# Cross attention of one batch interleaved with the front of the next batch

**Trace summary.** How to read it: one execution, slowest core, us unless ns; L and a number is a source line. 1 busy time by engine, 2 the same in 40 slices (tenths; PEclk the granted TensorE clock), 3 DMA queues, 4 the chain that set the end, 5 groups by cost and what they waited for, 6 DMA issues and landing times. The chain is left out here.

```text
span 3423.2 us, 41292 instructions
## 1 busy us (share of the span) xinstructions
PE 2837.8 (83%) x12584; PEld 1564.7 (46%) x12584; DVE 1986.4 (58%) x5674; ACT 1200.7 (35%) x3125; POOL 1123.2 (33%) x1100
## 2 busy tenths in 40 slices
PE   7899899898888998998988468788787878787666
PEld 4464564554654645545546234333333334343222
DVE  3564655545635636555456356667676757676654
ACT  2353344333523533443335113223332323233222
POOL 2102001011011020010110126466666666667665
PEclk9999999999999999999999679999999999899888
DMA  4000000000000000000000139799989899999998
GB/s 145 19 2 12 19 12 1 19 12 3 17 12 19 2 12 19 13 1 19 7 1 1 56 119 342 261 347 336 365 326 364 328 366 336 357 341 364 337 377 331
DMA packets 156974, 515.00 MB, mean 150 GB/s; under 512 B 16848, under 2 KB 27088, under 8 KB 156720
## 3 DMA queue, kind: packets, MB, share of 16 engines
q0 software_dynamic: 129024, 469.82, 36.6%
q1 hardware_dynamic: 24192, 36.95, 3.2%
q10 hardware_dynamic: 3504, 5.19, 0.5%
HBM read 504.56 MB, written 7.34 MB: 150 GB/s over the span
## 5 line engine op out<-in xcount | busy, mean ns | idle before, releaser
L1228 PE MATMUL e_ps_out<-e_rows,e_diag 128*128 128x512 f32 x1792 | 890.0, 647 | 286.0 <-ACT e_diag L1408 165.4
L1185 POOL DMA_INDIRECT e_rows<-in_experts,e_idx x896 | 911.6, 1017 | 463.4 <-issue 272.1
L1228 PEld LDWEIGHTS e_ps_out<-e_rows,e_diag 128*128 128x128 f32 x1792 | 363.2, 208 | 764.9 <-issue 641.4
L1346 DVE CUSTOM_DVE_ANT_0 e_rows<-e_rows,xn_all 128x512 f32<-128x512 f32 x896 | 569.4, 690 | 184.2 <-DMA e_rows<-in_experts,e_idx 149.3
L1408 ACT ACTIVATE e_diag<-ident_f,e_weight 128x128 f32<-128x128 f32 x896 | 286.4, 390 | 558.0 <-DVE e_weight L1357 226.4
L832 POOL TENSOR_TENSOR rstd<-var_eps,minus_half 112x2 f32<-112x2 f32 x16 | 11.5, 719 | 1165.9 <-DVE var_eps L518 1165.9
L689 DVE SCALAR_TENSOR_TENSOR ring<-ps_s,mask 112x750 f32<-112x750 f32 x256 | 239.8, 937 | 120.7 <-PE ps_s L447 120.7
L459 PE MATMUL ps_t<-ident,ring 112*125 112x112 f32 x1536 | 244.4, 298 | 32.9 <-ACT prob_t L796 32.9
L796 ACT COPY prob_t<-ps_t 125x336 f32<-125x336 f32 x512 | 200.1, 444 | 197.8 <-PE ps_t L459 197.8
L699 DVE CUSTOM_DVE_ANT_0 ring<-ring,mask_bias 112x750 f32<-112x750 f32 x256 | 240.9, 941 | 47.9 <-DVE ring L689 47.9
L788 ACT ACTIVATE ring<-ring,neg_max 112x750 f32<-112x750 f32 x256 | 237.3, 927 | 53.8 <-DVE neg_max L699 52.7
(11 more groups left out here) (159 smaller groups left out, 3261.9 us busy)
## 6 DMA issues: line engine op xcount, KB each, us to landing
e_rows<-in_experts,e_idx POOLq DMA_INDIRECT x896
ctx_t<-in_ctx_t SPq DMA_DIRECT2D x8, 1500.0 KB, 6.6
e_w_q<-in_ffn_wq SPq DMA_DIRECT2D x16, 256.0 KB
x_in<-in_x SPq DMA_DIRECT2D x8, 448.0 KB, 3.6
x_dram<-x ACTq DMA_DIRECT2D x8, 448.0 KB, 3.2
out<-acc SPq DMA_DIRECT2D x14, 256.0 KB
w_qkv<-in_w_qkv_t SPq DMA_DIRECT2D x1, 3072.0 KB, 21.2
acc<-x_dram SPq DMA_DIRECT2D x1, 3072.0 KB, 11.4
```

What stands on the lines that cost most here:

```text
L1185: pool.indirect_dma_start(rows[:, v % RING, k, :], None, table[:, :], bass.IndirectOffsetOnAxis(ap=idx[:, e:e + 1], axis=0))\
L1228: mm = nc.tensor.matmul(ps_out[t % 2][:], diag[:, HU * (v % ND) + k, :], rows[:, v % RING, k, D:], start=(s == 0 and k == 0), stop=(s == S ...
L1346: last = nc.vector.tensor_tensor_reduce(down, down, xn_all[:, t, :], 1.0, 0.0, ALU.mult, ALU.add, hidden[:, b, k:k + 1])
```

**Starting point.**

| what | value |
| --- | --- |
| profiled execution, its span | 3425.06 us, 3423.2 us |
| TensorE, VectorE, ScalarE, GpSimd busy, share of the span | 83%, 58%, 35%, 33% |
| one batch of the attention, 494.78 to 730.31 us | 235.53 us, TensorE busy 210.70 us, granted clock 0.94 |
| its front, 494.78 to 535.30 us | 40.52 us, TensorE busy 40.19 us, clock 1.00 |
| the end of the front, 535.30 to 546.50 us | 11.20 us, TensorE busy 5.77 us, clock 0.85 |
| end of the middle, 618.00 to 631.48 us | 13.48 us, TensorE busy 9.02 us, clock 0.87 |
| first scores of cross attention, 631.48 to 636.00 us | 4.52 us, TensorE busy 1.52 us, clock 1.00 |
| 16 pairs of cross attention, 631.48 to 716.0 us | 84.5 us |
| after it, 716.00 to 730.31 us | 14.3 us, output projection with its sums |

**Task.**

```python
x = x + self_attention(layernorm(x))      # rotary q, k; causal
x = x + cross_attention(layernorm(x), ctx)
x = x + experts(layernorm(x))

def cross_attention(x, y):                # per batch: q 224 rows, k and v 750 rows, 16 heads
    q, k, v = x @ Wq + bq, y @ Wk + bk, y @ Wv + bv
    att = (q @ k.T) / sqrt(32)            # per head
    att = att * mask - 1e10 * (1 - mask)
    return softmax(att) @ v @ Wo + bo
```

**Patch.** The front of batch b+1 is cut into 32 pieces, which stand in the programs of the engines between the pairs of batch b's cross attention; the front of batch 0 stands ahead of the loop, and the last batch's cross attention stands behind it, alone. To leave two of the four score banks to the front, a pair's scores come in two steps, the first 375 keys of both units and then the last 375; one masking instruction covers one step of both units, and VectorE takes masking and maxima in turn. The ring of score rows has 4 places in place of 6, and units are taken four heads of a tile at a time. The last weighing, the sums and the output projection move among the next batch's hyperbolic scores and self attention units. Two of the eight key groups move to the middle. The square roots of the norms move from ScalarE to GpSimd.

```diff
 # TensorE, cross attention
-for p in range(NU // 2 + 2):
-    if p < NU // 2:
-        cross_scores(p)
-    if p >= 2:
-        cross_weigh(p - 2)
-    if 1 <= p < NU // 2 + 1:
-        for u in (2 * p - 2, 2 * p - 1):
-            cross_turn(u)
+for p in range(NP + 1):
+    if p < NP:
+        cross_scores(b, p, 0)
+    if p >= 2:
+        cross_weigh(b, p - 2)
+    if p < NP:
+        cross_scores(b, p, 1)
+    if following is not None:
+        front(following, 2 * p)
+    if p >= 1:
+        cross_turn(b, 2 * p - 2)
+    if following is not None:
+        front(following, 2 * p + 1)
+    if p >= 1:
+        cross_turn(b, 2 * p - 1)
```

```diff
+def cross_scores(b, p, part):
+    if part == 1 or p >= 1:
+        pe.wait_ge(cs_masked.sem, cs_masked.at(b, 2 * p + part))
+    for i in range(2):
+        t, h = cross_unit(2 * p + i)
+        rows = head_rows_of(h)
+        mm = nc.tensor.matmul(bank[i][0:TT, 0:HC], q_t[rows, h // 4, t * TT:(t + 1) * TT],
+                              k_t[rows, h // 4, part * HC:(part + 1) * HC], start=True, stop=True)
+    mm.then_inc(cs_done.sem, 1)
```

```diff
 # VectorE, cross attention
-for u in range(NU):
-    masked(u)
-    shifted(u)
+if following is not None:
+    dve.wait_ge(x_loaded.sem, x_loaded.at(following, 16))
+    norm(following, x_in, 0)
+queries_out(b)
+for p in range(NP + 1):
+    for part in range(2):
+        if p < NP:
+            masked(b, p, part)
+        if p >= 1:
+            shifted(b, 2 * p - 2 + part)
+    if following is not None:
+        front(following, p)
+def masked(b, p, part):
+    t = cross_unit(2 * p)[0]
+    n = 2 * p % NRING
+    cols = slice(part * HC, (part + 1) * HC)
+    dve.wait_ge(cs_done.sem, cs_done.at(b, 2 * p + part + 1))
+    if 2 * p >= NRING and part == 0:
+        dve.wait_ge(cp_tr.sem, cp_tr.at(b, 2 * (2 * p + 2 - NRING)))
+    nc.vector.scalar_tensor_tensor(ring[:, n:n + 2, cols], ps_s[0][0:TT, :, 0:HC], 1.0 / SQRT_HD,
+                                   spread(mask[:, t, cols], 1, 2), ALU.mult, ALU.mult)\
+        .then_inc(cs_masked.sem, 1)
```

```diff
 # ScalarE, cross attention
-for u in range(NU):
-    cross_exp(u)
-    if u >= 1:
-        cross_turned(u - 1)
-cross_turned(NU - 1)
+for p in range(NP + 1):
+    if p >= 1:
+        for u in (2 * p - 2, 2 * p - 1):
+            cross_exp(b, u)
+            if u >= 1:
+                cross_turned(b, u - 1)
+    if following is not None:
+        front(following, p)
+cross_turned(b, NU - 1)
```

```diff
 # all engines: the loop over the batches
-with pe.Fori(0, B) as b:
-    ...
+for k in range(2 * NP):
+    front(0, k)
+middle(0, None)
+with pe.Fori(0, B - 1) as b:
+    cross(b, b + 1)
+    middle(b + 1, b)
+cross(B - 1, None)
```

More of the change, by code:

```diff
@@ L256, in weight, with next_inputs @@
                 sp.dma_start(dst[:], src.rearrange("(c p) n -> p c n", p=P)).then_inc(loaded, 16)
[L258 to L264, removed]
+            def next_inputs(b):
                 sp.wait_ge(xb_ready.sem, xb_ready.at(b, 1))
@@ new lines, in _ @@
+            weight(w_k, a["wk"], w_k_in)
+            sp.dma_start(ctx_t[:], batch_of(ctx_v, 0)).then_inc(ctx_loaded.sem, 16)
+            for dst, src in ((w_v, "wv"), (w_proj, "w_proj_t"), (w_q, "wq"), (w_o, "wo")):
+                weight(dst, a[src], weights_in)
+            next_inputs(0)
+            with sp.Fori(0, B - 2) as b:
+                store(b)
+                next_inputs(b + 1)
+            store(B - 2)
+            store(B - 1)
+            sp.wait_ge(x2_stored.sem, 16 * (B + 1))
@@ new lines, in qkv @@
+            def qkv(b, j, i):
+                t, part = j // 3, j % 3
+                if i == 0:
+                    pe.wait_ge(in_ready.sem, in_ready.at(b, min(j, 1) + 1))
+                    if j in (2, 3):
+                        pe.wait_ge(rot_parts.sem, rot_parts.at(b, j - 1))
+                    elif j == 4:
+                        pe.wait_ge(vs_ready.sem, vs_ready.at(b, 1))
+                    elif j == 5:
+                        pe.wait_ge(rot_parts.sem, rot_parts.at(b, 3))
+                for kc in (2 * i, 2 * i + 1):
+                    mm = nc.tensor.matmul(bank[2 + j % 2][0:TT, :], act_t[:, kc, t * TT:(t + 1) * TT],
+                                          w_qkv[:, kc, part * D:(part + 1) * D],
+                                          start=(kc == 0), stop=(kc == KC - 1))
+                if i == 1:
+                    mm.then_inc(qkv_done.sem, 1)
@@ new lines, in keys_group @@
+            def keys_group(b, g, i):
+                c, part = g // 2, g % 2
+                if i == 0:
+                    if g == 0:
+                        pe.wait_ge(ctx_loaded.sem, ctx_loaded.at(b, 16))
+                        pe.wait_ge(rot_parts.sem, rot_parts.at(b, 4))
+                    elif g == 1:
+                        pe.wait_ge(vs_ready.sem, vs_ready.at(b, 2))
+                    elif g < 4:
+                        pe.wait_ge(k_ready.sem, k_ready.at(b, g - 1))
+                    elif g == 4:
+                        pe.wait_ge(k_turned.sem, k_turned.at(b, 2))
+                    elif g == 5:
+                        pe.wait_ge(q_turned.sem, q_turned.at(b, 2 * NT))
+                    else:
+                        pe.wait_ge(v_ready.sem, v_ready.at(b, g - 1))
+                for kc in (2 * i, 2 * i + 1):
+                    mm = nc.tensor.matmul(bank[2 + g % 2][:, 0:HC], w_k[:, kc, c * P:(c + 1) * P],
@@ new lines, in turn_qk @@
+            def turn_qk(b, g):
+                t, r = g // 3, g % 3
+                pe.wait_ge(qk_scaled.sem, qk_scaled.at(b, 2 * t + min(r, 1) + 1))
+                if g < 2:
+                    pe.wait_ge(k_ready.sem, k_ready.at(b, g + 3))
+                elif g == 3:
+                    pe.wait_ge(k_turned.sem, k_turned.at(b, 1))
+                else:
+                    pe.wait_ge(q_turned.sem, q_turned.at(b, {2: 1, 4: 2, 5: 3}[g]))
+                for c in range(KC if r < 2 else 2):
+                    src = qk[:, 2 * t + r, c * P:(c + 1) * P] if r < 2 else qk[:, 2 * t + c, D:D + P]
+                    mm = nc.tensor.transpose(bank[2 + g % 2][:, c * TT:(c + 1) * TT], src, ident[0:TT, 0:TT])
+                mm.then_inc(qk_tr.sem, 1)
@@ new lines, in front, with hyp_scores @@
+            def front(b, k):
+                for stage, *part in FRONT_PE.get(k, ()):
+                    if stage == "turn_in":
+                        turn_in(b, *part)
+                    elif stage == "qkv":
+                        qkv(b, *part)
+                    elif stage == "keys":
+                        keys_group(b, *part)
+                    else:
+                        turn_qk(b, *part)
+            def hyp_scores(b, g):
+                t, hh = g // N_HYP, g % N_HYP
+                nk = (t + 1) * TT
+                if g >= N_HYP:
+                    pe.wait_ge(arg_ready.sem, arg_ready.at(b, g - N_HYP + 1))
+                for c in (KC - 1, KC):
+                    mm = nc.tensor.matmul(bank[hh][0:TT, 0:nk], q_m[:, 4 * c + hh, t * TT:(t + 1) * TT],
+                                          keys_t[:, c, 0:nk], start=(c == KC - 1), stop=(c == KC))
+                mm.then_inc(hyp_done.sem, 1)
@@ new lines, in cross_out_step, with self_scores @@
+            def cross_out_step(prev, m):
+                t, kc = m // KC, m % KC
+                if kc == 0:
+                    pe.wait_ge(act_ready.sem, act_ready.at(prev, 2 * NT + t + 1))
+                project(bank[2 + t], w_o, t, kc)
+            def self_scores(b, u):
+                t, h = UNITS[u]
+                nk = (t + 1) * TT
+                if u < 2:
+                    pe.wait_ge(arg_ready.sem, arg_ready.at(b, N_HYP + u + 1))
+                else:
+                    pe.wait_ge(s_shifted.sem, s_shifted.at(b, u - 1))
+                nc.tensor.matmul(bank[u % 2][0:TT, 0:nk], q_m[:, h, t * TT:(t + 1) * TT],
+                                 keys_t[:, h // 4, 0:nk], start=True, stop=True).then_inc(s_done.sem, 1)
@@ new lines, in self_turn, with self_weigh @@
+            def self_turn(b, u):
+                t, h = UNITS[u]
+                pe.wait_ge(p_ready.sem, p_ready.at(b, u + 1))
+                if u >= 2:
+                    pe.wait_ge(pt_ready.sem, pt_ready.at(b, u - 1))
+                for j in range(t + 1):
+                    mm = nc.tensor.transpose(ps_t[u % 2][0:TT, j * TT:(j + 1) * TT],
+                                             prob[:, u % 3, j * TT:(j + 1) * TT], ident[0:TT, 0:TT])
+                mm.then_inc(p_tr.sem, 1)
+            def self_weigh(b, u):
+                t, h = UNITS[u]
+                pe.wait_ge(pt_ready.sem, pt_ready.at(b, u + 1))
+                for j in range(t + 1):
+                    mm = nc.tensor.matmul(out_t(t, h), v_s[:, j, h * HD:(h + 1) * HD],
+                                          prob_t[0:TT, u % 2, j * TT:(j + 1) * TT], start=(j == 0), stop=(j == t))
+                mm.then_inc(pv_done.sem, 1)
@@ new lines, in cross_turn @@
+            def cross_turn(b, u):
```

(231 more changed lines are left out.)

452 lines of the change are left out of this document (151 added, 301 removed).

**Outcome.** New time over old: 1.2118, so slower.

The changed kernel takes 4154.42 us (median of 9 runs, 4148.62 to 4171.4) against 3429.75 us (median of 10 runs): 1.2118 times as long, with a 95% interval of 1.2098 to 1.2138. It is 725 us slower. The forecast was slower, at 3940 us; its range ended at 4130 us.

The account below looks back on a forecast made before the run. It took TensorE to bound cross attention and summed 3429 + 275 (seven batches, 39 more each) + 100 (last cross attention 90, start 10) to about 3805 us; with 135 for the clock it forecast 3940 us, range 3780 to 4130.

Parts of the forecast that it names:

- a ring: In cross attention, weighing pair p-2 waits through ScalarE's copy and exponential and VectorE's maximum and masking for scores issued just before.
- The chain: From those scores to ScalarE's copy: 0.94 + 0.94 + 0.93 + 0.44 us, with readouts and hand-overs about 3.8 us; TensorE has nothing.
- a like chain: In each cross attention pair, the second turn waits 3.8 us, of which the next batch's front fills 2.5.
- A pair was put at 11.4 us: A cross attention pair takes 0.75 + 3.8 + 1.34 + 0.75 + 3.8 + 0.92 = 11.4 us, against 4.75 before.
- 39 us more: A batch becomes 178 + 97 = 275 us in place of 235.5, 39 more, seven times.
- the last cross attention 90: The last batch's cross attention, alone without a next front, costs 90 us more.
- the start 10: The new start of the kernel costs 10 us more.
- 178 was used: The cross attention stage of 16 pairs takes about 178 us.
- the clock's term: 135 us added for TensorE's lower clock, in the last stage and about a quarter of the other pairs.
- TensorE's busy share of a pair (64%): In cross attention of the changed kernel, TensorE is busy some 64% of a pair.
- a stretch of 58%: After such a busy stretch the clock was granted at 0.58, and the weighing took 2.45 instead of 1.34 us.
- copies that run ahead of the ring: Faster case, chance 0.06: TensorE stays busy, some 20 us a batch are saved, ending near 3290 us.

**Why the prediction was right in its mechanism and wrong in its size.**

Main cause. The changed order of two in-order engines closed a ring through TensorE. On VectorE the maximum of a unit came to stand behind the masking of the next pair's first half-scores; on ScalarE the copy of a turned unit had always stood behind the next unit's exponential. So TensorE, ahead of each weighing, waits for a chain that begins with the scores it made just before: 3.35 us a pair, 381.1 us in the run, where it was 6.8 us before. These gaps also lowered TensorE's clock. With VectorE's two calls exchanged and all else kept, the kernel took 3406.63 us in place of 4154.42; with ScalarE's copy put ahead instead, 3522.87 us. Either cut removes most of that wait: 35.7 and 1.9 us of it are left in the run.

How the 725 us divide. Between the two profiles the span grew by 728.8 us (3423.2 to 4152.0). TensorE's busy time grew by 358.5 us (2837.8 to 3196.3) for the same 12584 matmuls, mostly because they ran at a granted clock of 0.70 in the stage of cross attention with the front and 0.50 in the last one (the first of these stages has 160.2 us of busy time, and 113.0 at a clock of 0.94 with VectorE's two calls exchanged). Its idle time grew by the other 370.3 us, and the waits ahead of the weighing by 374.3. With VectorE's two calls exchanged TensorE is busy for 2841.2 us, as before the change. By place, seven batches took 319.4 us each in place of 235.5, which is 587 us; the last stretch, from the end of the last self attention to the sums of the last batch, took 125 us more (240.8 against 115.6), the start 10 more and the rest 7.

Point by point:

- The forecast said that TensorE bounds cross attention and that a ring would make it wait ahead of each weighing. This held in every link: masking 0.94, maximum 0.93, exponential 0.92, copy. The chain was put at 3.8 us and measured 3.27 to 3.49 us.
- That the second turn of a pair waits for a like chain, which the front fills in part, held where there is no front: 1.83 us in the last stage. With the front's pieces in between, which are slow at the low clock, the turn itself waited 0.3 us in a whole batch.
- A pair was put at 11.4 us at the full clock; from this a batch was to cost 39 us more, the last cross attention 90, the start 10, in all 376 us without the clock. With matmuls that nobody reads put into the gap, and the clock so at 1.00, a pair takes 10.5 us with pieces of the keys and 11.2 us with pieces of the q/k/v projection. TensorE's idle time grew by 40.6 us a batch and by 370.3 us in all. That the sums come so near is partly luck: 16 times 11.4 is 182, where 178 was used; the idle time of the last stretch grew by 67 us, not 90; and waits of the front's own turns, some 6 us a batch, were not in the sum.
- The step that failed is the clock's term, 135 us "for the last stage and about a quarter of the other pairs". TensorE's longer busy time is 358.5 us; the sum without the clock and this would have made about 4164 us. The forecast went by TensorE's busy share of a pair (64%), held against a stretch of 58% ahead of a low clock in the trace before (10.54 us of busy time in the 18.00 us up to 636.00 answer to it; the stretch at 0.58 itself was busy for 6.14 of 6.40 us), and gave no reason for the quarter. The last stage ran at 0.50 nearly throughout, as forecast. But in the other stages every pair with the gap paid: the 14 weighings of pairs 2 to 15 in one batch took 1.99 to 2.46 us, where 1.34 is their time at the full clock. Behind the gap the clock was at its lower level, and it came back only late in the pair. From the trace after, the stretch that begins with a weighing behind its gap, and the rest of that pair (busy time of each engine, then the clock):

```profile
506.20:512.00 5.80, 5.74 (x30) 3.23 (x31) 1.72 (x4) 0.34 (x2) 0.00 (x0) 0.50 0.00 0
512.00:516.20 4.20, 4.20 (x19) 2.48 (x17) 1.34 (x5) 1.79 (x4) 1.99 (x2) 0.94 0.00 0
```

Three waits of the front's own turns for ScalarE and VectorE (1.88, 0.69 and 3.51 us in one batch) came on top, and there the clock stood at 0.50 for 40 us. So the mean was 0.70, where a quarter of the pairs at half clock would leave about 0.87 (an estimate, by the count of pairs). The trace before had shown a like fall at the start of cross attention, behind a wait of 3.00 us: the clock was 1.00 from 631.48 to 636.00 us, while TensorE waited, and 0.54 from 636.00 to 641.40 us, where it was busy throughout.

```profile
636.00 2.42 PE L447 MATMUL ps_s<-k_t,q_t 32*112 32x375 f32 x8 [3.00 <-DVE ring L689]
...
644.20 2.45 PE L470 MATMUL ps_o<-prob_t,v_c 125*32 125x112 f32 x24
```

The forecast had put a longer wait, 3.8 us, into every pair, and did not give every pair the clock that follows such a wait.

- With matmuls that nobody reads in the gap the kernel took 3936.52 us (one run), 218 less. So the gap lowers the clock, and not the mix of small matmuls: with the ring cut on VectorE the same 12584 matmuls, with nothing added, have a clock of 0.94 in a stage with the front and 0.92 in the last one. The Trainium skill (TensorE: Matmul & The Clock Gate, section "HAM oscillation — how this bites in real kernels") tells of a kernel that falls to the half clock in every tile, because TensorE waits between tiles for data. The runs agree in kind, with 0.50 in the last stage, where TensorE waits 3.27 and 1.83 us in each pair, and 0.94 with those gaps filled.
- The way to a faster time was named as copies that run ahead of the ring, with TensorE busy throughout, at about 3290 us. With ScalarE's copy put ahead the kernel took 3522.87 us: one wait of 1.82 us in each pair of the last stage was left, at a clock of 0.57. With the ring cut on VectorE it is 3406.63 us, 0.9937 of before (0.9911 to 0.9963). A batch then takes 227.9 us on average in place of 235.5 (from the end of the first self attention to the end of the last, 1736.8 less 141.3 us, over 7, against 1778.1 less 129.3): 7.6 us saved, not some 20. Of the 53 us in seven batches, 12 go to a longer start, and 17 to the last stretch from self attention to the end of cross attention (133.0 us against 115.6).

What stays open: the kernel with VectorE's two calls exchanged was expected at 3370 us, from the times of a pair, and took 37 us more; how these divide is not shown. The trace has short waits of the front's turns and of the weighing; none was removed by itself.

**What to carry to other kernels.**

When work is interleaved on engines that run in order, follow each wait through the program order of every engine it crosses: a consumer that is put behind the next item's producer step can tie an item to one that starts later, and a pipeline turns into a serial ring although no engine has more to do. Put what finishes the older item first, on each engine; here that was two lines in the other order, and 748 us. Price a recurrent gap on TensorE twice, as the wait and as the matmuls around it at half the clock: here the waits ahead of the weighing grew by 374 us and TensorE's busy time by 358 us.

**What was not expected of the hardware.**

The half clock did not end. In the last batch's stage of the changed kernel TensorE was busy for 8.60 of each 13.70 us, with waits of 3.27 and 1.83 us, and the clock stayed at 0.50 for 177.4 us without rising. With ScalarE's copy put ahead, one wait of 1.82 us in 10.35 us was left and TensorE was busy for 128.2 of 161.9 us, yet the clock was 0.57; with VectorE's maximum ahead, waits of 0.72 and 0.29 us in 5.71 us and a like share of busy time, 81.8 of 100.8 us, went with 0.92. So the busy share alone did not tell the clock. It holds the clock's own effect: the same four score matmuls count 1.59 us of busy time at 0.50 and 0.89 us at 1.00.

Useless work made the changed kernel faster: with 28 matmul records (3.34 us) put into each gap, a pair took 10.52 us in place of 13.61, and the kernel 3936.52 us (one run) in place of 4154.42.
